# Moving the identity steps, warming, bias matrix and early weights at the start of a two-block layer on eight cores

## The chip, the cores and the metric

One Trainium2 chip, all eight of its cores, one launch. Each core computes 256 of the 2048 output tokens and holds the 1024 tokens of its batch, so every core runs the same program on its own data, and nothing passes between cores. The metric is device time in microseconds of the slowest core. The kernel before has a median of 249.41 us over 3 runs (249.08 to 249.49).

## The reference

Two layer blocks on x of shape (2, 1024, 128), each of the form x + attention(norm x) + ffn(norm x). What matters here is the first attention, whose projections the start of the kernel prepares:

```python
h = (x - mu) / jnp.sqrt(var + EPS_LN) * ln_w + ln_b
qkv = h @ qkv_w.T + qkv_b
qkv = qkv.reshape(B, N, 3, NUM_HEADS, HEAD_DIM)
...
q = q / jnp.maximum(jnp.linalg.norm(q, axis=-1, keepdims=True), EPS_NORM)
k = k / jnp.maximum(jnp.linalg.norm(k, axis=-1, keepdims=True), EPS_NORM)
attn = jax.nn.softmax(jnp.einsum('bhqd,bhkd->bhqk', q, k) * scale, axis=-1)
out = jnp.einsum('bhqk,bhkd->bhqd', attn, v)
return x + out @ out_w.T + out_b
```

Beside it the first block has a gated FFN whose weights and inputs pass through a blockwise 4-bit quantiser. The second block has linear attention with 4 heads and a mixture of 160 experts (top 8) with a shared expert.

## The kernel before

Each engine has its own program, written out by hand, and they meet at counters (semaphores). The table SCHEDULE (line 36) says at which score step each side job goes; the change does not touch it.

**Stages.** (1) Start, 0 to about 18 us: load x and the early weights, fold the norm's scale and centring into the projection weights, project all tokens, normalise the first heads. (2) First attention: 128 exponentials of 128x1024 on ScalarE (line 477), scores on TensorE (line 1068), values on TensorE (line 1082), with FFN and quantiser jobs between. (3) The experts, on TensorE (lines 1249 and 1267). The start decides when stage 2 begins.

**x.** SP issues three loads of x (line 338): 2 tiles, 2 tiles, then 4 tiles. The first two count on ld_x0, the third on ld_x1. After ld_x1, SP issues the FFN weights, `late`, the biases and the shared expert's weights (lines 342 to 347). **early** holds the transposed projection weights qkvT (384 columns) and four columns of norm parameters (tile wE). ScalarE's queue issues it as its first instruction (line 447), on ld_early.

**The identity.** GpSimd clears ident and writes its diagonal (lines 382 to 385), on ident_pool. VectorE makes ident16 from it (line 959) and centre = ident - 1/128 (line 960, centre_dve). GpSimd goes on to clear VS, the buffer of the values with their column of ones (lines 386 to 388, vs_pool). VectorE goes on to the statistics of x (line 964) and the root chain that ends in sd (line 971).

**Warming.** TensorE runs warm_up(2), two fp32 products of 512 columns on a tile of ones (line 1364), whose result nobody reads. They stand ahead of everything else on its queue.

**TensorE's order after that** (from line 1367): inputs_first_T(0) and (1) transpose x's two halves (line 1013, "x's copies" once ScalarE writes them into HT); folded_weights (line 1020) multiplies the weights by centre_w; folded_bias (lines 1027 and 1028) makes the matrix of biases BB from ln_b and bias_row; few(t) for 8 tiles (line 1036) projects the first heads; then qkv and qkv_bias (lines 1044 and 1049). folded_weights has to wait for centre_w, folded_bias for ln_b.

**ScalarE's order**, all copies through line 426: one_row; inputs(0), which writes the first half of HT; centre_w (needs early and centre); inputs(1), the second half of HT; ln_b (line 457, needs early); the copy WC of the folded weights; the copy BB; then the eight diagonal matrices SD from sd.

```python
inputs(0)
act.wait_ge(S["ld_early"], 16)
act.wait_ge(S["centre_dve"], 1)
copy(centre_w[:, :], centre[:, :], scale=cols[:, 0:1]).then_inc(S["centre_act"], 1)
inputs(1)
nc.scalar.activation(ln_b[:, :], ident[:, :], ACT.Identity, bias=cols[:, 1:2], scale=0.0)
```

In the profile PU and Hn are the names of buffers that WC, BB and SD share, and PS is the result memory of TensorE.

Of the kernel before, what the change touches and what calls it, by code (L numbers as in the profile page):

```python
# [15 lines left out]
P = 128  # L16
# [59 lines left out]
def two_block_layer_kernel(nc, x, early, late, bias, w_gate, w_up, w_down, sh_downT, experts, sel_base, outT_dram):  # L76
# [4 lines left out]
    CH = GT * P  # L81
# [67 lines left out]
    with es:  # L149
# [8 lines left out]
        def bank(k):  # L158
            return PS[:, k, :]

        VALUES_BANK, ACC_BANK = 6, 7
# [31 lines left out]
        HT = sb("HT", [P, T], F32)  # L193
# [141 lines left out]
        @block.sync  # L335
        def _(sp):
            for a, b, g in ((0, OWN, 0), (OWN, GT, 0), (GT, NT, 1)):
                sp.dma_start(X[:, a:b, :], x[P * a:P * b, :].rearrange("(p t) d -> p t d", t=b - a))\
                  .then_inc(S[f"ld_x{g}"], 16)
            sp.wait_ge(S["ld_x1"], 16)  # L340
            for n, a in enumerate((w_gate, w_up)):
                sp.dma_start(gu_raw[0:FP, FA * n:FA * n + FA, :], a.rearrange("(a p) h -> p a h", p=FP))\
                  .then_inc(S["ld_ffn"], 16)
            sp.dma_start(dn_raw[:, :], w_down).then_inc(S["ld_down"], 16)
            sp.dma_start(wL[:, :], late).then_inc(S["ld_late"], 16)
            sp.dma_start(wB[:, :], bias[3 * D:].partition_broadcast(P)).then_inc(S["ld_bias"], 16)
            sp.dma_start(shdT[:, :], sh_downT).then_inc(S["ld_shd"], 16)

            def expert_weights(n):
                if n >= WSLOTS:  # L350

                    sp.wait_ge(S["down_pe"], CHUNK // ITEM * (n - WSLOTS + 1))
                sp.dma_start(W[:, n % WSLOTS, :, :, :], experts[n]).then_inc(ld_w[n % WSLOTS], 16)

            def combine_weights(n):
                if n >= CSLOTS:

                    wait_products(sp, CHUNK // ITEM * (n - CSLOTS + 1) - 1)
                for h in range(2):
                    sp.dma_start(CB[INTER * h:INTER * h + INTER, n % CSLOTS, :, :],  # L360
                                 spread[n, h, :, :].partition_broadcast(INTER)).then_inc(ld_c[n % CSLOTS], 16)

            sp.wait_ge(S["drained"], filled_count(("qt", 1)))
            for n in range(WSLOTS):
                expert_weights(n)

            sp.wait_ge(S["drained"], filled_count(("c", 0)))
            rows = spread.rearrange("c h k n -> (c h k) n")
            for g in range(2):
                sp.dma_start(rows[HE * g:HE * g + HE, :], cwT[:, g, :]).then_inc(S["cwT_out"], 16)  # L370
            sp.wait_ge(S["cwT_out"], 32)
            for n in range(NCHUNK):
                combine_weights(n)
                if CSLOTS <= n < NCHUNK - WSLOTS + CSLOTS:
                    expert_weights(n + WSLOTS - CSLOTS)
            sp.wait_ge(S["mt_act"], 1)
            sp.dma_start(outT_dram, MT[:, :]).then_inc(S["stored"], 16)
            sp.wait_ge(S["stored"], 16)

        @block.gpsimd  # L380
        def _(pool):
            nc.gpsimd.memset(ident[:, :], 0.0)
            pool.drain()
            nc.gpsimd.affine_select(out=ident[:, :], in_=ident[:, :], compare_op=ALU.not_equal, fill=1.0,
                                    base=0, pattern=[[-1, P]], channel_multiplier=1).then_inc(S["ident_pool"], 1)
            nc.gpsimd.memset(VS[:, :, :, :], 0.0)
            pool.drain()
            nc.gpsimd.memset(VS[:, :, :, HD0], 1.0).then_inc(S["vs_pool"], 1)

            pool.wait_ge(S["k4_dve"], 1)  # L390
            for g in range(NG):
                for t in range(GT * g, GT * g + GT):
                    last = nc.gpsimd.tensor_scalar(XN[:, t, :], X[:, t, :], mv[:, t, 0:1], ir[:, 0, t:t + 1],  # L393
                                                   ALU.subtract, ALU.mult)
                last.then_inc(S["xn_pool"], 1)
            pool.drain()

            nc.gpsimd.memset(hmask[:, :], 0.0)
            pool.drain()
            for h in range(H1):  # L400
                r = slice(HD1 * h, HD1 * h + HD1)
                last = nc.gpsimd.memset(hmask[r, r], 1.0)
            last.then_inc(S["mask_pool"], 1)
            pool.drain()

            pool.wait_ge(S["exp_act"], RESIDUAL_AT)
            nc.gpsimd.tensor_tensor(X[:, :, :], X[:, :, :], XN[:, :, :], ALU.add)  # L407
            pool.drain()
            pool.wait_ge(S["drained"], filled_count(("bo", 0)))
            nc.gpsimd.tensor_tensor(X[:, :, :], X[:, :, :], OB[:, :].unsqueeze(1).broadcast_to([P, NT, D]),  # L410
                                    ALU.add).then_inc(S["res_pool"], 1)

            pool.wait_ge(S["xn1_dve"], 1)
            nc.gpsimd.tensor_tensor(RES[:, :, :], X[:, 0:OWN, :], XN1[:, :, :], ALU.add)
            pool.drain()
            nc.gpsimd.tensor_tensor(RES[:, :, :], RES[:, :, :], outb1.unsqueeze(1).broadcast_to([P, OWN, D]),
                                    ALU.add).then_inc(S["fin_pool"], 1)

            for n in range(NITEM - BY_DVE):
                pool.wait_ge(S["drained"], filled_count(("p", n)))  # L420
                weighted(pool, nc.gpsimd, n).then_inc(S["hm_pool"], 1)

        @block.scalar
        def _(act):
# [7 lines left out]
            def heads(t):  # L432
# [11 lines left out]
                copy(VS[:, t, :, 0:HD0], src[:, 2 * D:3 * D].rearrange("p (h d) -> p h d", d=HD0),  # L444
                     scale=ir[:, 1, t:t + 1]).then_inc(S["qkv_act"], 1)

            act.dma_start(wE[:, :], early).then_inc(S["ld_early"], 16)
            act.wait_ge(S["bz_dve"], 1)
            act.dma_start(bias_row[0:1, :], bias[0:3 * D].partition_broadcast(1)).then_inc(S["ld_qkvb"], 16)
            act.wait_ge(S["ident_pool"], 1)  # L450
# [2 lines left out]
            act.wait_ge(S["ld_early"], 16)  # L453
            act.wait_ge(S["centre_dve"], 1)
            copy(centre_w[:, :], centre[:, :], scale=cols[:, 0:1]).then_inc(S["centre_act"], 1)
            inputs(1)
            nc.scalar.activation(ln_b[:, :], ident[:, :], ACT.Identity, bias=cols[:, 1:2], scale=0.0)\
                .then_inc(S["lnb_act"], 1)
            act.wait_ge(S["wc_pe"], 1)
            copy(WC, bank(4)[:, 0:3 * D]).then_inc(S["wc_act"], 1)  # L460
            act.wait_ge(S["bb_pe"], 1)
# [545 lines left out]
        def _(pe):  # L1007
# [303 lines left out]
            def fill(item):  # L1311
                kind, n = item
                if kind in WORK:
                    if kind == "A":
                        second_attention(n)
                    elif kind == "warm":
                        warm_up(1)
                    return
                if kind == "h":
                    last = heads_T(n)  # L1320
                elif kind == "kt":
                    last = second_T(K4, item)
                elif kind == "qt":
                    last = second_T(Q4, item)
                elif kind == "bt":
                    last = value_bias_T()
                elif kind == "bo":
                    last = out_bias()
                elif kind == "o":
                    last = out_T(n)  # L1330
                elif kind == "w":
                    last = weights_T(n)
                elif kind == "x":
                    last = inputs_T(n)
                elif kind in ("g", "u"):
                    last = gate_up(kind, n)
                elif kind == "f":
                    last = hidden_T(n)
                elif kind == "a":
                    last = attended_T(n)  # L1340
                elif kind == "d":
                    last = down_out(n)
                elif kind == "X":
                    last = own_T()
                elif kind == "H":
                    last = twice_T(n)
                elif kind == "r":
                    last = route()
                elif kind == "s":
                    last = shared_gate()  # L1350
                elif kind == "c":
                    last = combine_T()
                elif kind == "p":
                    if n == 0:
                        shared_down()
                    last = items_gates(n)
                last.then_inc(S["filled"], 1)
                if kind == "p" and n >= DOWN_LAG:
                    items_downs(n - DOWN_LAG)

            def warm_up(n):

                for _ in range(n):
                    MM(bank(ACC_BANK), HT[:, 0:P], HT[:, 0:CH], start=True, stop=True)

            pe.wait_ge(S["warm_dve"], 1)
            warm_up(2)
            pe.wait_ge(S["ident_pool"], 1)
            inputs_first_T(0)
            inputs_first_T(1)  # L1370
# [88 lines left out]
```

## Time and profile before

| what | value |
|---|---|
| median of 3 runs | 249.41 us |
| the profiled execution's own time | 249.45 us |
| its span, slowest core (core 4) | 247.8 us |
| spans of the eight cores | 244.9 to 247.8 us |
| busy: TensorE / VectorE / ScalarE / GpSimd | 92% / 69% / 68% / 26% of the span |
| chain that ended last: TensorE / VectorE / ScalarE | 76% / 11% / 6% |

The profile is of one execution. Spans run from a core's first to its last instruction; 1.65 us of the execution's time lie outside the slowest core's span. Busy shares are averages over three stages with different limits. "Chain" rows give what ended last, followed back step by step. A matmul of fp32 data shows as two records. PE is TensorE, PEld its weight loads, DVE VectorE, ACT ScalarE, POOL GpSimd, SP the engine that only issues transfers; a q behind a name is that engine's issuing queue.

### The profile page before, as it was taken

How to read it: one execution, taken by the hardware profiler on the slowest of the kernel's cores; microseconds unless marked ns; L12 is line 12 of the kernel's file. 1: busy time of each engine (PE TensorE's matmuls, PEld its weight loads, DVE VectorE, ACT ScalarE, POOL GpSimd, SP SyncE). 2: the span in 40 equal slices, each digit the busy share in tenths (PEclk: the TensorE clock that was granted, in tenths of full speed). 3: DMA queues.
4: the chain of work that ended last, by engine and by line, in shares of the span. 5: the costliest groups of instructions: out<-in, count | busy, mean ns of one | idle time of the engine just before them, and what ended most of it. 6: DMA issues, size and time to landing. Idle time of an engine off the chain costs nothing.

```text
span 247.8 us, 4208 instructions; the slowest of 8 cores (244.9 to 247.8 us)
## 1 busy us (share of the span) xinstructions
PE 226.9 (92%) x1482; PEld 128.3 (52%) x1482; DVE 169.9 (69%) x432; ACT 167.7 (68%) x227; POOL 65.6 (26%) x62
## 2 busy tenths in 40 slices
PE   7896869989888989989998999999989999999995
PEld 3673223223222234534554744644458898887984
DVE  7786985995369729785988513695567565895452
ACT  2767968999989988789784787888853213322520
POOL 7009100000300000320004632243134626766210
PEclk9999979999999999999999999999999999999999
DMA  4610000000000000194049991651545877995000
GB/s 117 167 33 0 3 1 3 0 0 0 3 0 4 0 0 4 11 330 170 0 126 235 241 248 30 169 169 19 155 133 143 220 185 180 292 246 131 3 0 21
DMA packets 8252, 23.49 MB, mean 95 GB/s; under 512 B 1159, under 2 KB 2856, under 8 KB 8232
## 3 DMA queue, kind: packets, MB, share of 16 engines
q1 hardware_dynamic: 8086, 23.02, 35.6%
q8 instruction: 12, 0.20, 0.3%
q10 hardware_dynamic: 146, 0.20, 0.2%
q14 instruction: 8, 0.07, 0.1%
HBM read 22.92 MB, written 0.29 MB: 94 GB/s over the span
## 4 chain that ended last, share of the span: by engine, by line
PE 76%; DVE 11%; ACT 6%; issue 3%; DMA 2%; SPq 0%; DVEq 0%; ACTq 0%
PE PS L1082 20%; PE PS L1267 14%; PE PS L1249 13%; PE PS L1068 8%; ACT E L477 5%; PE PS L1179 4%; PE PS L1200 2%; DMA X<-x 2%; PE PS L1044 2%; PE PS L1152 1%; PE PS L1049 1%; PE PS L1185 1%; PE PS L1106 1%; PE PS L1305 1%; PE PS L1274 1%
## 5 line engine op out<-in xcount | busy, mean ns | idle before, releaser
L477 ACT ACTIVATE E<-PS 128x1024 f32<-128x1024 f32 x128 | 122.9, 1027 | 18.4 <-PE PS L1068 18.3
L325 POOL TENSOR_TENSOR HM<-PU,CB 128x512 f32<-128x512 f32 x37 | 47.7, 1297 | 78.3 <-DVE PU L873 56.0
L1082 PE MATMUL PS<-E,VS 128*32 128x512 f32 x512 | 62.4, 606 | 0.0
L495 ACT ACTIVATE gu_raw<-PS 128x512 f32<-128x512 f32 x40 | 23.7, 598 | 36.9 <-PE PS L1249 36.7
L873 DVE SCALAR_TENSOR_TENSOR PU<-gu_raw,PS 128x512 f32<-128x512 f32 x40 | 27.2, 685 | 28.4 <-ACT gu_raw L495 18.1
L1249 PE MATMUL PS<-XT,W 128*128 128x256 f32 x160 | 41.5, 383 | 1.2 <-DVE PU L873 1.2
L1267 PE MATMUL PS<-HM,W 128*128 128x256 f32 x160 | 40.7, 379 | 0.0
L1068 PE MATMUL PS<-QKT 32*128 32x512 f16 x256 | 33.3, 388 | 6.6 <-ACT E L477 6.0
L1249 PEld LDWEIGHTS PS<-XT,W 128*128 128x128 f32 x160 | 29.1, 190 | 7.2 <-DVE PU L873 2.5
L1267 PEld LDWEIGHTS PS<-HM,W 128*128 128x128 f32 x160 | 30.3, 190 | 4.1
L1068 PEld LDWEIGHTS PS<-QKT 32*128 32x128 f16 x256 | 8.6, 91 | 41.3 <-ACT E L477 34.7
L1082 PEld LDWEIGHTS PS<-E,VS 128*32 128x32 f32 x512 | 13.4, 110 | 27.5 <-issue 20.9
L1179 PE MATMUL PS<-guT,HT 128*128 128x352 f32 x32 | 13.5, 504 | 1.9 <-DVE QKT L751 0.8
L407 POOL TENSOR_TENSOR X<-X,XN 128x1024 f32<-128x1024 f32 x1 | 2.4, 2371 | 38.3 <-ACT E L477 38.3
L410 POOL TENSOR_TENSOR X<-X,OB 128x1024 f32<-128x1024 f32 x1 | 2.4, 2364 | 34.8 <-DVE OB L886 34.8
L393 POOL TENSOR_SCALAR XN<-X,mv,ir 128x128 f32<-128x128 f32 x8 | 6.5, 824 | 12.8 <-DVE K L697 12.8
L906 DVE COPY Gs<-PS 128x352 f32<-128x352 f32 x8 | 4.2, 522 | 8.3 <-PE PS L1179 8.3
L804 DVE SCALAR_TENSOR_TENSOR HF<-Gs,PS 128x352 f32<-128x352 f32 x8 | 4.2, 521 | 7.2 <-PE PS L1179 7.0
L1179 PEld LDWEIGHTS PS<-guT,HT 128*128 128x128 f32 x32 | 4.9, 188 | 6.8 <-issue 3.5
L488 ACT ACTIVATE TH<-Gs 128x352 f32<-128x352 f32 x8 | 4.0, 497 | 5.2 <-DVE Gs L906 5.1
L650 DVE TENSOR_SCALAR qe<-qy 128x352 int32<-128x352 int32 (+2 forms) x13 | 7.1, 581 | 0.0
L658 DVE SCALAR_TENSOR_TENSOR qy<-qe,qy 128x352 f32<-128x352 f32 (+2 forms) x13 | 7.0, 568 | 0.1
(200 smaller groups left out, 274.5 us busy)
## 6 DMA issues: line engine op xcount, KB each, us to landing
W<-experts SPq DMA_DIRECT2D x20, 512.0 KB, 6.8
CB<-spread SPq DMA_DIRECT2D x40, 256.0 KB, 6.2
wL<-late SPq DMA_DIRECT2D x1, 432.0 KB, 5.3
X<-x SPq DMA_DIRECT2D x2, 128.0 KB, 2.9
X<-x SPq DMA_DIRECT2D x1, 256.0 KB, 4.9
wB<-bias SPq DMA_DIRECT2D x1, 208.0 KB, 6.0
wE<-early ACTq DMA_DIRECT2D x1, 194.0 KB, 3.0
gu_raw<-w_gate SPq DMA_DIRECT2D x1, 176.0 KB
```

What stands on the lines that cost most here:

```text
L325: return ops.tensor_tensor(HM[:, n % HRING, :, :], PU[:, n % HRING, :, :], CB[:, c % CSLOTS, k:k + ITEM, :], ALU.mult)
L393: last = nc.gpsimd.tensor_scalar(XN[:, t, :], X[:, t, :], mv[:, t, 0:1], ir[:, 0, t:t + 1], ALU.subtract, ALU.mult)
L477: nc.scalar.activation(E[:, g % ERING, :, :], PS[:, b:b + 2, :], ACT.Exp, scale=SCALE0).then_inc(S["exp_act"], 1)
L495: nc.scalar.activation(PT[:, n % PRING, :, :], item_bank(("p", n)).rearrange("p (k n) -> p k n", k=ITEM), ACT.Tanh, scale=0.5).then_inc(S[ ...
L650: sent(k, TS(e.bitcast(I32), y.bitcast(I32), 0x7F800000, None, ALU.bitwise_and))
L658: sent(k, STT(y, e, MAGIC, y, ALU.mult, ALU.add))
L873: STT(PU[:, n % HRING, :, :], PT[:, n % PRING, :, :], 1.0, src, ALU.add, ALU.mult)\
L1068: last = MM(bank(2 * BUFFER[g] + u % 2), KT[r, n, P * k:P * k + P], QT[r, n, CH * c:CH * c + CH], start=True, stop=True)
L1082: last = MM(PS[32 * c:32 * c + 32, VALUES_BANK, :], VS[:, k, HG * n + c, :], E[:, u // 2 % ERING, u % 2, :], start=(k == 0), stop=(k == NT ...
L1179: return MM(o[:, 0:I0], XQT[:, P * t:P * t + P], guT[:, w, :], start=True, stop=True)
L1249: last = MM(o[:, OT * i:OT * i + OT], expert_weights(j, GATE), XT[:, :], start=True, stop=True)
L1267: last = MM(acc, expert_weights(ITEM * n + i, DOWN), HM[:, n % HRING, i, :], start=False, stop=False, skip_group_check=True)
```

## The change

Four edits. GpSimd waits for VectorE's centre before it clears VS. The second warming product has 256 columns in place of 512 (768 columns in all). ScalarE computes ln_b ahead of inputs(1). The load of early leaves ScalarE's queue and becomes SP's fourth, behind the three of x and ahead of the wait for ld_x1. The warm branch in `fill` changes its argument only; no entry of the table calls it.

```diff
--- before.py
+++ after.py
@@ -337,6 +337,7 @@
             for a, b, g in ((0, OWN, 0), (OWN, GT, 0), (GT, NT, 1)):
                 sp.dma_start(X[:, a:b, :], x[P * a:P * b, :].rearrange("(p t) d -> p t d", t=b - a))\
                   .then_inc(S[f"ld_x{g}"], 16)
+            sp.dma_start(wE[:, :], early).then_inc(S["ld_early"], 16)
             sp.wait_ge(S["ld_x1"], 16)
             for n, a in enumerate((w_gate, w_up)):
                 sp.dma_start(gu_raw[0:FP, FA * n:FA * n + FA, :], a.rearrange("(a p) h -> p a h", p=FP))\
@@ -383,6 +384,7 @@
             pool.drain()
             nc.gpsimd.affine_select(out=ident[:, :], in_=ident[:, :], compare_op=ALU.not_equal, fill=1.0,
                                     base=0, pattern=[[-1, P]], channel_multiplier=1).then_inc(S["ident_pool"], 1)
+            pool.wait_ge(S["centre_dve"], 1)
             nc.gpsimd.memset(VS[:, :, :, :], 0.0)
             pool.drain()
             nc.gpsimd.memset(VS[:, :, :, HD0], 1.0).then_inc(S["vs_pool"], 1)
@@ -444,7 +446,6 @@
                 copy(VS[:, t, :, 0:HD0], src[:, 2 * D:3 * D].rearrange("p (h d) -> p h d", d=HD0),
                      scale=ir[:, 1, t:t + 1]).then_inc(S["qkv_act"], 1)
 
-            act.dma_start(wE[:, :], early).then_inc(S["ld_early"], 16)
             act.wait_ge(S["bz_dve"], 1)
             act.dma_start(bias_row[0:1, :], bias[0:3 * D].partition_broadcast(1)).then_inc(S["ld_qkvb"], 16)
             act.wait_ge(S["ident_pool"], 1)
@@ -453,9 +454,9 @@
             act.wait_ge(S["ld_early"], 16)
             act.wait_ge(S["centre_dve"], 1)
             copy(centre_w[:, :], centre[:, :], scale=cols[:, 0:1]).then_inc(S["centre_act"], 1)
-            inputs(1)
             nc.scalar.activation(ln_b[:, :], ident[:, :], ACT.Identity, bias=cols[:, 1:2], scale=0.0)\
                 .then_inc(S["lnb_act"], 1)
+            inputs(1)
             act.wait_ge(S["wc_pe"], 1)
             copy(WC, bank(4)[:, 0:3 * D]).then_inc(S["wc_act"], 1)
             act.wait_ge(S["bb_pe"], 1)
@@ -1314,7 +1315,7 @@
                     if kind == "A":
                         second_attention(n)
                     elif kind == "warm":
-                        warm_up(1)
+                        warm_up(2 * P)
                     return
                 if kind == "h":
                     last = heads_T(n)
@@ -1360,11 +1361,11 @@
 
             def warm_up(n):
 
-                for _ in range(n):
-                    MM(bank(ACC_BANK), HT[:, 0:P], HT[:, 0:CH], start=True, stop=True)
+                MM(bank(ACC_BANK), HT[:, 0:P], HT[:, 0:CH], start=True, stop=True)
+                MM(bank(ACC_BANK)[:, 0:n], HT[:, 0:P], HT[:, 0:n], start=True, stop=True)
 
             pe.wait_ge(S["warm_dve"], 1)
-            warm_up(2)
+            warm_up(2 * P)
             pe.wait_ge(S["ident_pool"], 1)
             inputs_first_T(0)
             inputs_first_T(1)
```

On SP's queue, from the start of the kernel, before:

```order
L338 DMA X<-x 128x256 x2
L338 DMA X<-x 128x512
L342 DMA gu_raw<-w_gate 88x4x128 [waits ld_x1]
L342 DMA gu_raw<-w_up 88x4x128
L344 DMA dn_raw<-w_down 128x352
```

and with the change:

```order
L338 DMA X<-x 128x256 x2
L338 DMA X<-x 128x512
L340 DMA wE<-early 128x388
L343 DMA gu_raw<-w_gate 88x4x128 [waits ld_x1]
L343 DMA gu_raw<-w_up 88x4x128
```

The early weights now stand fourth on SP's queue; everything behind them keeps its place.

On ScalarE, from its first instruction to the copy BB (the two rows PU<-PS are WC and BB), before:

```order
L447 DMA wE<-early 128x388
L449 DMA bias_row<-bias 1x384 [waits bz_dve]
L426 ACT_TABLE_LOAD
L426 ACTIVATE one_row<-ident 128x128 [waits ident_pool]
L426 ACTIVATE HT<-PS 128x512 [waits hT_pe]
L426 ACTIVATE centre_w<-centre,wE 128x128 [waits centre_dve,ld_early]
L426 ACTIVATE HT<-PS 128x512 [waits hT_pe]
L457 ACTIVATE ln_b<-ident,wE 128x128
L426 ACTIVATE PU<-PS 128x384 [waits wc_pe]
L426 ACTIVATE PU<-PS 128x384 [waits bb_pe]
```

and with the change:

```order
L450 DMA bias_row<-bias 1x384 [waits bz_dve]
L428 ACT_TABLE_LOAD
L428 ACTIVATE one_row<-ident 128x128 [waits ident_pool]
L428 ACTIVATE HT<-PS 128x512 [waits hT_pe]
L428 ACTIVATE centre_w<-centre,wE 128x128 [waits centre_dve,ld_early]
L457 ACTIVATE ln_b<-ident,wE 128x128
L428 ACTIVATE HT<-PS 128x512 [waits hT_pe]
L428 ACTIVATE PU<-PS 128x384 [waits wc_pe]
L428 ACTIVATE PU<-PS 128x384 [waits bb_pe]
```

The load of early is gone from ScalarE, and ln_b has moved from behind the second copy of x to ahead of it, so that it no longer stands behind a wait for TensorE's transposes.

## Rows read from the trace of the kernel before

**Rows 1.** Spans and mean granted TensorE clock, by core

```profile
core 1: 245.2 us, clock 1.000
...
core 3: 247.0 us, clock 0.993
core 4: 247.8 us, clock 0.993
core 5: 245.9 us, clock 0.993
```

**Rows 2.** Chain of waits, core 4, 0 to 20 us: start us, us, what

```profile
1.63 4.94 DMA X<-x
...
6.62 0.67 PE PS L1013 x4
...
7.31 0.60 ACT HT L426
7.91 0.30 ACT ln_b L457
...
8.25 0.91 PE PS L1027 x2
9.16 0.65 PE PS L1028 x2
9.81 1.70 PE PS L1036 x16
```

**Rows 3.** Instructions in time, core 4, start to 16 us: start us, us, what

```profile
0.73 1.32 SPq L338 DMA_DIRECT2D X<-x  x3
...
1.45 3.78 PE L1364 MATMUL PS<-HT 128*128 128x512 f32 x4 [1.45 <-DVE HT L956]
1.45 3.51 POOL L386 MEMSET VS<- 128x4096 f32 x1
...
1.79 3.31 DVE L960 TENSOR_SCALAR centre<-ident 128x128 f32<-128x128 f32 x1
...
5.03 0.85 DVE L964 BATCH_NORM_STATS2 stats<-X 128x6 f32<-128x128 f32 x4
5.08 0.32 POOL L388 MEMSET VS<- 128x128 f32 x1
...
6.61 0.39 ACT L426 ACTIVATE centre_w<-centre,wE 128x128 f32<-128x128 f32 x1
...
15.19 0.37 ACT L426 ACTIVATE VS<-PS,ir 128x128 f32<-128x128 f32 x1
```

**Rows 4.** Transfers by line, core 4: count, KB each, us from issue to landing

```profile
wL<-late SPq DMA_DIRECT2D x1, 432.0 KB, 5.3
X<-x SPq DMA_DIRECT2D x2, 128.0 KB, 2.9
X<-x SPq DMA_DIRECT2D x1, 256.0 KB, 4.9
...
wE<-early ACTq DMA_DIRECT2D x1, 194.0 KB, 3.0
```

**Rows 5.** Instructions in time, core 1, ScalarE

```profile
6.02 0.39 ACT L426 ACTIVATE centre_w<-centre,wE 128x128 f32<-128x128 f32 x1
```

**Rows 6.** Chain of waits, core 1

```profile
8.79 1.70 PE PS L1036 x16
```

**Rows 7.** Transfers by line, core 1

```profile
X<-x SPq DMA_DIRECT2D x1, 256.0 KB, 3.5
```

**Rows 8.** Chain of waits, core 3

```profile
9.08 1.70 PE PS L1036 x16
```

**Rows 9.** Transposes of x on TensorE, core 1, then core 5

```profile
4.88 1.04 PE L1013 MATMUL PS<-ident,X 128*128 128x128 f32 x8
...
5.02 2.00 PE L1013 MATMUL PS<-ident,X 128*128 128x128 f32 x8
```

**Rows 10.** Stretch of core 4: busy us by engine, clock (PEclk), DMA share, GB/s

```profile
34.00:36.00 2.00, 2.00 (x18) 0.71 (x19) 1.35 (x4) 0.49 (x1) 0.00 (x0) 0.50 0.00 0
```

## The prediction

> **What bounds the kernel now.** I read the spans of the cores first. Core 4 is the slowest at 247.8 us, core 1 has 245.2 us, core 3 247.0 us [rows 1]. The profiled execution took 249.45 us, 1.65 us more than core 4's span and 0.04 us above the median of the runs, so I reckon against 249.45 and take the result as the median too. About 0.2%, 0.5 us, is what a measurement of this kernel can tell from no change.
>
> The change works in the first 10 us only, so the next view is core 4's chain of waits there [rows 2]. It is one line of dependences: the third load of x is issued at 1.63 us and lands 4.94 us later, at 6.57; its transposes take 0.67 us, the second copy HT 0.60, ln_b 0.30, and then the two halves of the bias matrix (0.91 and 0.65 us) stand on TensorE ahead of the first heads' projection, which begins at 9.81 us. That moment, "few", is the hinge: from there on the chain is TensorE back to back (1.70 us, and more behind it).
>
> Does a shift of few reach the end? Compare cores of one execution. Few begins at 8.79 us on core 1 [rows 6], 9.08 on core 3 [rows 8], 9.81 on core 4 [rows 2]. Cores 3 and 4 differ by 0.73 us in few and by 0.8 us in span [rows 1, 2, 8]: the shift is carried whole. Cores 1 and 3 differ by 0.29 us in few and by 1.8 us in span. The rest, 1.5 us, goes with TensorE's granted clock: core 1 has a mean of 1.000, core 3 of 0.993, and core 4, with 0.993 as well, shows 0.50 in 34 to 36 us, which is 1.2 of 2.4 GHz [rows 1, 10]. Core 5 has the same mean of 0.993 and yet only 245.9 us [rows 1], so its half-clock stretch must fall where it costs little. So I forecast core 4's kind of core, and count a moved few one for one.
>
> **The change, part by part.**
>
> *VS cleared behind centre.* The clearing (3.51 us from 1.45) and VectorE's centre (3.31 us from 1.79) run side by side and end together at 5.0 to 5.1 us [rows 3]. A step of 128x128 that takes 3.3 us is one that was held. With GpSimd waiting, I estimate centre done by 2.3 us: a step of this size takes 0.37 to 0.39 us on ScalarE [rows 3], and there are two on VectorE from about 1.7. That is worth nothing by itself: its reader centre_w ran at 6.61 us, behind the first copy of x [rows 3]. What it removes is a limit: centre would otherwise hold VectorE until 5.1 us. The new wait costs GpSimd some 0.8 us: clearing ends at 2.3 + 3.5 = 5.8, the ones at about 6.2, and the first reader is the ScalarE copy into VS at 15.19 us [rows 3]. Nine microseconds of cover; behind the wait on GpSimd stands nothing else before 18 us. The clearing now lies beside VectorE's statistics. Bounds for these: no delay (0.85 us for four while the 0.32 us clearing ran [rows 3]), or held until 5.8 us, 0.8 us later than now. Held, they would end at 6.7, about when the second half of x lands, so a delay of at most 0.1 us on the root chain, which has more slack than that before the diagonal matrices are used. Cost zero.
>
> *Warming of 768 columns.* Two products of 512 columns take 3.78 us from 1.45 [rows 3]. Dropping 256 of 1024 columns saves a quarter of the streaming, about 0.87 us, so TensorE is free at 4.2 to 4.3 us. SP issues x's three loads from 0.73 us on, 0.45 us apart (1.32 us for the three [rows 3], the third at 1.63 [rows 2]), so the second goes out at 1.18 and, with the 2.9 us of its row [rows 4], lands at 4.1. The first transposes start 0.8 us sooner and the first copy HT is done by about 5.9. Nothing on core 4's chain gains, as that went through the second half of x; on cores such as 1 and 3, where x was early, it lifts the old limit.
>
> *ln_b ahead of the second copy, early fourth on SP.* These two go together. Old: few = landing of x + 3.24 us (6.57 to 9.81) [rows 2]. New: once early has landed at E, ScalarE runs centre_w and ln_b back to back, and TensorE runs folded weights and both bias halves back to back. Core 1 shows that pattern already: centre_w began at 6.02 us, few at 8.79 [rows 5, 6], 2.77 us, all three products included. With 0.03 us from landing to start, few = E + 2.80. The second copy (0.60) and WC's copy fit beside the bias products: by these rows WC's product is done some 1.4 us after E, and few comes 1.4 us after that.
>
> So all hangs on E. Before, early landed 3.0 us after its issue at the start of ScalarE's queue [rows 4] and was not used until 6.6. Now it goes out one issue behind x's third load, at 2.08. Bounds: 3.0 us as in its own row gives E = 5.1; the 5.3 us of `late`, the fourth in its own series on SP [rows 4], gives 7.4; x's third load took 4.9 us on core 4 and 3.5 on core 1 [rows 4, 7], which gives 7.0 and 5.6. For the slowest core I take another reading. The four loads carry 128 + 128 + 256 + 194 = 706 KB, and all of it had landed by 6.57 us. In the new order the same 706 KB go out, with early last and x's third load no longer sharing with it; the last byte should land when the last byte landed, 6.57, and x sooner, between core 1's 5.1 and that. I take E = 6.5, a little under it, since the quick cores pull that way. The Trainium skill (DMA: Bandwidth & Descriptors, "Queues, rings and completion order") says that SP's and ScalarE's queues are rings on the same 16 engines, served in turns. By that rule the move only reorders the bytes: E near 6.57, gain 0.4. The latency row by itself would give 7.0 and a gain of nothing.
>
> *Sum.* few = 6.5 + 2.80 = 9.30 against 9.81: a gain of 0.51 us. 249.45 - 0.5 = 248.95, which I give as **248.9 us**. With E from 5.6 to 7.4 the gain runs from 1.4 to -0.4; the far bound of 5.1 would make it 1.9.
>
> *What else moves.* SP issues the weights behind ld_x1 sooner, as x lands; they join the tail of early, which is ahead of them on the queue. ScalarE's queue is free of one issue of 0.4 us before its table load; nothing waits there. The biases' product needs bias_row, issued at 1.8 us as before.
>
> **The rivals.**
>
> *B, early lands early.* Without two queues contending, x and early are both in by 5.6 to 6.0 us, as x was on core 1 (1.63 + 3.5 = 5.1) [rows 7]. few = 8.4 to 8.8 on the slowest core, gain 1.0 to 1.4, 248.0 to 248.4 us. For it: core 1 and core 3 show quick landings in the same execution. Against: core 4's did not, and the slowest of eight counts.
>
> *C, early is the new wait, nothing gained.* Early, issued some 1.3 us later and last in line, lands at 6.9 to 7.4. Gain 0.1 to -0.4, 249.35 to 249.85 us.
>
> *D, the clock rises later (slower).* What the clock does at the start can be read from the transposes: eight take 1.04 us on core 1 and 2.00 us on core 5 [rows 9]. Core 5 is still at half clock at 7 us, after TensorE had been occupied from 1.45 us with hardly a gap. Now TensorE has less to do: it pauses from about 5.2 to the landing of x, and from about 6.6 until folded weights can start at 7.1. If the clock stays at 1.2 GHz through folded weights and the bias halves, each of the three (0.65 us [rows 2]) takes 0.65 us more, +1.95 us, and up to 1.7 us more if few is caught too [rows 2]. On a core of core 5's kind (245.9 us [rows 1]) that gives 247.4, which hides under core 4's kind. It decides once it meets a core with the late half-clock stretch, or pushes one into it (another 1.5 us): 249.45 - 0.5 + 1.95 = 250.9, or 245.9 + 1.65 - 0.5 + 1.95 + 1.5 = 250.5 us. A partial one (one product at half clock) gives 249.7 to 250.2. For it: a quarter of the warming is gone exactly where the clock is undecided on some cores. Against: few cores are that late. By the Trainium skill (TensorE: Matmul & The Clock Gate, "What's actually happening") the throttled clock is the default and activity releases it, so fewer columns can only delay the release: that rule stands behind this rival.
>
> *E, the half-clock stretch at 34 us spares every core.* Then the slowest loses 1.5 us more: about 247.4 us. Core 4 showed it [rows 10] and core 3's time speaks for it, so it needs luck on all eight.
>
> **How the numbers follow.** Forecast (gain 0.2 to 0.8, E about 6.2 to 6.8): 0.42. B 0.20, C 0.16, D 0.17, E 0.05. Half of the forecast's case lies beyond 0.5 us. Faster by over 0.2%: 0.21 + 0.20 + 0.05 = 0.46. Within: 0.21 + 0.13 of C = 0.34. Slower: 0.03 + 0.17 = 0.20. The range takes in the forecast, B whole, C, and the lower half of D: 248.0 to 250.6 us; left out are E and the upper half of D, 0.13. The likeliest case's own range is 248.6 to 249.3.
>
> **What would show it.** Right: centre ends near 2.3 us; the first transposes begin near 4.3; centre_w begins within 0.1 us of early's landing, ln_b right behind it; folded weights and both bias halves without a gap; few begins 2.8 us after early lands, near 9.3 on the slowest core and 0.5 earlier than its fellow before; and the first exponential moves with it. Wrong: early landing later than 7 us (C) or before 6 on all cores (B); records of lines 1020 to 1028 twice as long on some core (D); statistics of x held until GpSimd's clearing ends; or few earlier and the end not, which would mean that something behind few does not follow it.

## The result and the profile after

The changed kernel takes 250.07 us, the median of 22 runs (249.2 to 251.32), against 249.5 us (248.09 to 249.88, 22 runs) for the kernel before. The ratio is 1.004, with a 95% interval of 1.0025 to 1.0054: slower by 0.4%, outside what the measurement leaves open. (The ratios of this document are formed from the single runs and are not quotients of medians: here the two medians give 1.0023, the two means 1.0039.) In a few executions of the experiments one die ran at a lower granted clock and took some per cent longer; the medians below include these, the ratios and mean spans do not. The forecast was 248.9 us, 0.2% faster, so the time moved the other way. The result lies in the stated range of 248.0 to 250.6 and comes from the rival called D, the clock that rises later.

The profiled execution took 250.67 us. The spans of four of its cores, with the mean granted clock of TensorE:

```profile
core 0: 246.2 us, clock 0.991
core 1: 245.7 us, clock 1.000
...
core 3: 248.9 us, clock 0.993
...
core 7: 246.0 us, clock 0.993
```

One core is 1.8 us above the next slowest (247.1 us, core 5). Before, the slowest was core 4 with 247.8, and core 3 had 247.0 [rows 1]. The other six stand at or below the 247.0 us of core 2. So the question is what core 3 has that they have not.

Its chain of waits at the start (start us, us, what) is the counterpart of [rows 2] and [rows 8]:

```profile
1.64 4.29 DMA X<-x
...
7.09 1.51 PE PS L1021 x2
...
10.87 1.70 PE PS L1037 x16
```

The first heads' projection, "few", begins at 10.87 us. Before it began at 9.08 on this core [rows 8] and at 9.81 on core 4 [rows 2]. The landing of x is not the cause: 1.64 + 4.29 = 5.93 us, 0.6 us sooner than core 4's before. The same stretch, instruction by instruction in time (start us, us, engine, line, operation, what it had waited for):

```profile
1.72 0.16 DVE L960 CAST ident<-ident 128x128 f16<-128x128 f32 x1
1.80 0.21 DVE L961 TENSOR_SCALAR centre<-ident 128x128 f32<-128x128 f32 x1
...
2.07 3.51 POOL L388 MEMSET VS<- 128x4096 f32 x1 [0.56 <-DVE centre L961]
...
4.05 0.87 DVE L965 BATCH_NORM_STATS2 stats<-X 128x6 f32<-128x128 f32 x4 [2.04 <-DMA X<-x]
...
4.17 1.07 PE L1014 MATMUL PS<-ident,X 128*128 128x128 f32 x4
...
5.98 1.12 PE L1014 MATMUL PS<-ident,X 128*128 128x128 f32 x4 [0.73 <-DMA X<-x]
...
6.44 0.40 ACT L428 ACTIVATE centre_w<-centre,wE 128x128 f32<-128x128 f32 x1 [0.56 <-DMA wE<-early]
6.75 0.39 ACT L457 ACTIVATE ln_b<-ident,wE 128x128 f32<-128x128 f32 x1
...
6.99 1.62 PE L1021 MATMUL PS<-wE,centre_w 128*128 128x384 f32 x2
...
8.40 1.49 PE L1028 MATMUL PS<-wE,ln_b 128*128 128x384 f32 x2
...
9.68 1.19 PE L1029 MATMUL PS<-bias_row,one_row 128*128 128x384 f32 x2
```

Down to ln_b everything is as the forecast had it. Centre ends at 2.01 us and the clearing runs behind it. Statistics of x take 0.87 us beside that clearing, so they are not held. Transposes begin at 4.17, 0.85 us sooner than the 5.02 of core 5 in [rows 9]. early was issued at 2.10 and lands at about 6.4, and centre_w and ln_b run back to back. Then the three products of TensorE take 1.62, 1.49 and 1.19 us. On core 7 of the same execution the same lines read:

```profile
4.32 1.08 PE L1014 MATMUL PS<-ident,X 128*128 128x128 f32 x4
5.72 0.66 PE L1014 MATMUL PS<-ident,X 128*128 128x128 f32 x4 [0.31 <-DMA X<-x]
6.73 0.88 PE L1021 MATMUL PS<-wE,centre_w 128*128 128x384 f32 x2 [0.35 <-ACT centre_w L428]
7.45 0.81 PE L1028 MATMUL PS<-wE,ln_b 128*128 128x384 f32 x2
8.09 0.81 PE L1029 MATMUL PS<-bias_row,one_row 128*128 128x384 f32 x2
8.74 1.87 PE L1037 MATMUL PS<-PU,HT 128*128 128x64 f32 x16
```

Read the two together. Four transposes take 1.08 us at the lower clock level, 1.2 GHz, and 0.66 at the upper, 2.4 GHz. Core 7 rises between its two groups of four; core 3 does not and is still low in the bias halves at 8 to 10 us. From the start of folded weights (L1021) to few is 2.01 us on core 7 (6.73 to 8.74), as forecast, and 3.72 us on core 3 (6.99 to 10.71). Views of instructions in time put few 0.16 to 0.17 us ahead of the chain of waits, which has 10.87 here; the counts below all use instructions in time.

The granted clock by windows can't be used for this: it reads 1.00 on every core before 12 us, also where products take twice their time, since the trace has no clock record yet and the view counts such a stretch as full speed. The first record of a core is one at full speed, and where it starts tells the rise: 10.45 us on core 3, 5.42 on core 7, between 5.1 and 6.5 us on all cores but core 3. The durations above fit this on both cores.

Before and after on core 3, few went from 8.91 to 10.71 us in that view, +1.80, and the span from 247.0 to 248.9 us, +1.9: the delay is carried whole. Core 3 also shows the late half-clock stretch, as core 4 did before [rows 10], and as core 3 did itself (clock 0.62 in 32 to 34 us, 0.52 in 34 to 36), so that this is no part of its +1.9. By windows (busy us of PE, PEld, DVE, ACT, POOL, then granted clock, DMA share, GB/s):

```profile
32.00:34.00 2.00, 0.36 (x8) 0.07 (x4) 1.97 (x3) 2.00 (x3) 0.00 (x0) 1.00 0.00 0
34.00:36.00 2.00, 1.40 (x12) 0.89 (x12) 1.34 (x5) 0.40 (x1) 0.00 (x0) 0.59 0.00 0
36.00:38.00 2.00, 2.00 (x16) 0.52 (x16) 1.86 (x6) 1.75 (x2) 0.00 (x0) 0.56 0.01 4
```

TensorE has 0.36 us of work in the window from 32 us, and the clock in the next two is 0.59 and 0.56 of full speed. Core 3 pays for both, the late release at the start and this stretch. (A mean clock of 0.993 doesn't by itself mean this stretch: core 5 before has its half clock at 24 to 28 us, 0.61 and 0.54 in the two windows of 2 us.)

Finally the transfers, as in [rows 4] (count, KB each, us from issue to landing):

```profile
X<-x SPq DMA_DIRECT2D x2, 128.0 KB, 2.7
X<-x SPq DMA_DIRECT2D x1, 256.0 KB, 4.3
...
wE<-early SPq DMA_DIRECT2D x1, 194.0 KB, 4.3
```

early took 4.3 us where its own row before gave 3.0 on core 4 (3.4 on core 3), and x's third load 4.3 where it was 4.9 on core 4 (4.0 on core 3). The landing at about 6.4 us is what the reading by bytes had given (6.5).

### The profile page after: what moved, and what is told of

Its sections match the earlier page's. It is cut to its first block, busy times and chain, and to the rows that moved or that the text cites. A ratio compares the mean times of both kernels' runs of the same rounds, so it can differ in the third digit from the quotient of the medians.

```text
span 248.9 us, 4208 instructions; the slowest of 8 cores (245.7 to 248.9 us)
## 1 busy us (share of the span) xinstructions
PE 228.0 (92%) x1482; PEld 129.4 (52%) x1482; DVE 167.0 (67%) x432; ACT 167.9 (67%) x227; POOL 65.8 (26%) x62
## 4 chain that ended last, share of the span: by engine, by line
PE 76%; DVE 10%; ACT 7%; issue 3%; DMA 2%; SPq 0%; DVEq 0%; ACTq 0%
PE PS L1083 20%; PE PS L1268 14%; PE PS L1250 13%; PE PS L1069 8%; ACT E L478 6%; PE PS L1180 4%; PE PS L1201 2%; DMA X<-x 2%; PE PS L1045 2%; PE PS L1153 1%; PE PS L1050 1%; PE PS L1186 1%; PE PS L1107 1%; PE PS L1306 1%; PE PS L1275 1%
```

## The experiments

Three theories, by the letters that the expectations use. **W**: the missing 256 columns of warming let TensorE's clock rise late on some cores; nothing else in the change costs time. **P**: what delays the rise is the pause that the change opens on TensorE between the transposes and folded weights, because early now lands last. **S**: an earlier start brings more cores into the late half-clock stretch at 32 to 38 us. A late release is told by folded weights and the bias halves at twice their time, with few beyond 10 us. Each ratio is to the kernel before, run beside it on the same chip, whose median was 249.34 us in the first group, 249.45 in the second and 249.14 in the third.

### Full warming in the changed kernel

```diff
-            warm_up(2 * P)
+            warm_up(CH)
```

> The changed kernel with its warming put back to 1024 columns; all else as changed. Theory W (the missing 256 columns let the half clock last longer on single cores, +2 us there): that loss goes, the gain of the earlier first-heads projection (0.4 to 0.8 us) stays; ratio 0.996 to 0.999 against before, and no core with line 1021's records near 1.6 us in the profile. Rival P (the pause before the folded weights, made by the late early weights, is what delays the clock, whatever the warming): still slower, 1.002 to 1.005. Rival S (the half-clock stretch at 32 to 37 us now catches more cores): 1.000 to 1.003, since only the shift decides.

249.38 us, ratio 0.9997 (0.9983 to 1.0012). No core of the profiled execution has a late release: few lies at 8.70 to 9.16 us. Five of eight have the late half-clock stretch. The loss is gone, but there is no gain in its place.

### Short warming alone, in the kernel before

```diff
-            warm_up(2)
+            warm_up(2 * P)
```

The body of warm_up changes with it, as in the change itself.

> The kernel before with warming of 768 columns alone. Theory W: slower than before, 1.004 to 1.008, as the clock is released later on single cores and nothing is gained on the slowest. Rival P: same as before, 0.999 to 1.001, since the second transposes, ln_b and the early weights lie as before. Rival S: same.

249.83 us, ratio 1.0033 (1.0015 to 1.0051). One part of the change, by itself, gives nearly the whole of its loss. Five of eight cores release late. Core 1 of it, TensorE in time:

```profile
5.05 1.94 PE L1013 MATMUL PS<-ident,X 128*128 128x128 f32 x8 [0.67 <-DMA X<-x]
7.20 1.62 PE L1020 MATMUL PS<-wE,centre_w 128*128 128x384 f32 x2 [0.21 <-ACT centre_w L426]
8.61 1.49 PE L1027 MATMUL PS<-wE,ln_b 128*128 128x384 f32 x2
9.89 1.30 PE L1028 MATMUL PS<-bias_row,one_row 128*128 128x384 f32 x2
```

The first idle stretch ahead of the transposes is 0.67 us, put down to x; with 1024 columns the warming fills it up to 5.02 us [rows 9]. Here early lands as before, so P's pause from a late early is absent, and the release is still late.

### early back on ScalarE's queue

```diff
-            sp.dma_start(wE[:, :], early).then_inc(S["ld_early"], 16)
...
+            act.dma_start(wE[:, :], early).then_inc(S["ld_early"], 16)
```

> The changed kernel with the early weights back at the head of ScalarE's queue. Theory W: the warming is still short, but TensorE's pause before the folded weights shrinks by 0.4 us or more and goes in part to x's second half; between 1.000 and 1.005. Rival P: the delay of the clock goes and so does the loss, 0.995 to 0.999; x's third load lands at 5.1 to 6.6 us again.

249.75 us, ratio 1.0018 (1.0001 to 1.0035). Two cores release late (few 11.07 and 10.46 us). It is still slower than before, as W has it, where P had a gain. The loss is smaller than the 1.004 of the change, but the two intervals overlap, so this run alone doesn't say that early's place costs nothing.

### Small products between the transposes

```diff
             inputs_first_T(0)
+            filler(1)
             inputs_first_T(1)
+            filler(2)
```

filler(n) issues n products of the identity with itself, 128 columns each, into a bank that nobody reads at that time.

> The changed kernel with one 128-column product behind the first transposes and two behind the second, of the identity with itself, read by nobody: 768 + 384 columns in all, with the last ones in TensorE's pause. Theory W (columns before the release) and rival P (no pause) both: the release is in time on nearly every core, and the folded weights start as early or up to 0.3 us later on cores where early lands quickly; 0.996 to 0.999. Rival S: 1.000 to 1.003, unchanged from the changed kernel's 1.004 or a little under it.

249.29 us, ratio 1.0002 (0.9988 to 1.0015), no late release, few at 8.53 to 9.62 us. Work on TensorE in the gap repairs the release as the 256 columns do. It doesn't gain either. On a core with a low clock the products themselves stand ahead of folded weights: on core 4 they run from 6.91 us, folded weights begin at 7.68, and few at 9.62.

### The late half-clock stretch taken away, in the kernel before

```diff
 def heads_T(n):
+    if n == 1:
+        for _ in range(8):
+            MM(free_bank(("h", n))[:, 0:P], ident[:, :], ident[:, :], start=True, stop=True)
     pe.wait_ge(S["q4_dve"], 2)
```

> The kernel before with eight 128-column products of the identity (1.7 us at full clock) in TensorE's idle time of 31.3 to 33.5 us, ahead of the transposes of the second heads; nobody reads them. If the half-clock stretch at 32 to 37 us follows that idle time and costs its cores 1.5 us (rival S's premise): no core shows it in the profile, the spans of the slow kind fall by 1.5 us, ratio 0.993 to 0.996. If the stretch comes from something else: 1.000, or up to 1.002 where the products hold up the transposes.

248.47 us (6 runs), ratio 0.9956 (0.9938 to 0.9973). Core 0, TensorE in time, then by windows:

```profile
31.13 0.40 PE L1068 MATMUL PS<-QKT 32*128 32x512 f16 x4
31.45 2.05 PE L1124 MATMUL PS<-ident 128*128 128x128 f32 x16
33.76 0.38 PE L1106 MATMUL PS<-ident,Q 128*128 128x128 f16 x4 [0.26 <-DVE K L697]
```

```profile
32.00:34.00 2.00, 1.74 (x19) 1.58 (x18) 1.97 (x6) 1.56 (x2) 0.00 (x0) 1.00 0.00 0
34.00:36.00 2.00, 2.00 (x27) 0.71 (x24) 1.68 (x5) 0.90 (x1) 0.00 (x0) 1.00 0.02 4
```

The kernel before waits there for VectorE's K; on core 3 the transposes behind that wait read:

```profile
32.80 0.58 PE L1106 MATMUL PS<-ident,Q 128*128 128x128 f16 x4 [2.24 <-DVE K L697]
```

The eight products fill 2.05 us of it. On four of the eight cores a wait of 0.25 to 0.26 us is left behind them, so there they cost nothing; on the four others the transposes follow right behind, and a small delay isn't excluded. The clock stays at full speed where core 3 above had 0.59. None of the eight cores has the late stretch; the mean span of all cores over all runs falls from 246.53 to 245.85 us. As a kernel time that is worth 249.45 - 248.47 = 0.98 us of the slowest core.

### Both kinds of products in the changed kernel

The edits of the last two experiments, on the changed kernel.

> The changed kernel with the three fillers of e4 at the start and the eight of e5. If theory W and the premise of S both hold, the earlier first-heads projection shows at last: 0.990 to 0.995, and faster than e5 by 0.3 to 0.7 us. If the two are the same thing counted twice: like e5.

248.66 us, ratio 0.998 (0.9961 to 0.9999), few at 8.64 to 9.43, no late stretch. The foretold gain over the eight products alone (0.3 to 0.7 us) isn't there: their ratio was 0.9956, with an interval that overlaps this one.

### The three other parts one by one, in the kernel before

ln_b alone moved ahead of the second copy:

```diff
-            inputs(1)
             nc.scalar.activation(ln_b[:, :], ident[:, :], ACT.Identity, bias=cols[:, 1:2], scale=0.0)\
                 .then_inc(S["lnb_act"], 1)
+            inputs(1)
```

> The kernel before with ln_b ahead of the second copy of x alone. Core 4's chain before ran through x's third load, its transposes, the copy and ln_b; with early landed long before, the bias matrix no longer waits for x: first-heads projection at 9.0 to 9.2 us instead of 9.3 to 9.6 on cores where x lands late. Theory W: 0.998 to 1.000, no late release of the clock. Rival S: up to 1.001.

249.05 us, ratio 0.9977 (0.9963 to 0.9992), few at 8.72 to 9.22. This is a gain, and the largest of the four parts.

GpSimd's wait alone:

```diff
+            pool.wait_ge(S["centre_dve"], 1)
             nc.gpsimd.memset(VS[:, :, :, :], 0.0)
```

> The kernel before with GpSimd's wait for centre alone. Centre done by 2.1 us as in the changed kernel, but its reader waits for the first copy of x, which waits for the warming: all theories 0.999 to 1.001. The statistics of x start at 4.1 us instead of 5.0; if that mattered to the chain, 0.998.

249.37 us, ratio 0.9995 (0.9983 to 1.0008), few at 9.05 to 9.88: nothing, as costed.

early alone on SP's queue:

```diff
+            sp.dma_start(wE[:, :], early).then_inc(S["ld_early"], 16)
...
-            act.dma_start(wE[:, :], early).then_inc(S["ld_early"], 16)
```

> The kernel before with early fourth on SP alone (warming 1024, ln_b behind the second copy). The second half of x lands at 5.0 to 6.0 us instead of up to 6.6, early at 5.9 to 6.5, before centre_w starts at 6.6: first-heads projection at 9.1 to 9.3 us on all cores, instead of up to 9.9. Ratio 0.998 to 1.000. If rival S is real (an earlier start meets more late half-clock stretches), 0.999 to 1.001 with more than half of the cores in the late stretch.

249.5 us, ratio 1.0008 (0.9991 to 1.0026), few at 9.15 to 9.67. x and early have landed by 6.6 us, and the 1024 columns still hold the first transposes until 5.02 us. No late release here either, so early landing last doesn't delay it by itself.

### Combinations

The ln_b move and the eight products, on the kernel before:

> The two edits that were faster alone: ln_b ahead of the second copy, and the eight products ahead of the second heads' transposes. If their gains are independent (0.9977 and 0.9956): 0.992 to 0.995, the best so far.

248.26 us, ratio 0.9963 (0.994 to 0.9987), few at 8.46 to 9.41, mean span 245.29 against 246.25 us. The lowest mean span of all, and faster than both kernels of this case. By the ratio it can't be told from the eight products alone (0.9956).

Full warming and the eight products, on the changed kernel:

> e1 (the changed kernel with 1024 columns of warming) plus the eight products. Rival S says that e1's gain at the start (projection at 9.0 to 9.2) was eaten by more late half-clock stretches; without these it must show: 0.991 to 0.995, like e10. If e1's gain was lost elsewhere: like e5, 0.9956 or more.

248.98 us, ratio 0.999 (0.9975 to 1.0004). No late release, no late stretch, few at 8.79 to 9.37. It was to be as fast as the last one, if the late stretches alone had eaten the gain. Its mean span is 245.68 us, 0.39 more, while the intervals of the two ratios overlap. It differs from that one by early's queue and GpSimd's wait, and of these neither did anything alone (0.9995 and 1.0008).

The eight products on the changed kernel as it is, with its 768 columns:

> The changed kernel as it is plus the eight products: late stretches gone, late release of the clock left. Theory W by itself: slower than e11 by 0.2 to 0.6%, ratio 0.996 to 1.000, with runs whose slowest core stands 1.5 to 2 us above its other cores. If the late release alone were harmless: like e11.

249.27 us, ratio 1.0014 (0.9998 to 1.0031). Five of eight cores release late. Core 5:

```profile
7.29 1.62 PE L1021 MATMUL PS<-wE,centre_w 128*128 128x384 f32 x2
8.71 1.49 PE L1028 MATMUL PS<-wE,ln_b 128*128 128x384 f32 x2
```

It has no half-clock stretch later on at all, and few at 10.89 us. Its span is 247.6 us, 1.3 us under core 3 of the changed kernel. The late release seems to cost here too, 1.0014 against 0.999 with full warming, though the intervals overlap; without the late stretch the worst core of the profiled execution is less far out (248.2 us, core 6).

### More profiled executions of both kernels, to count cores

The same two kernels again, all eight cores read.

> A second look at the kernel before, for counts over cores: how many release the clock late (folded weights and the bias halves at twice their duration), how many have the half-clock stretch at 32 to 37 us. Rival S: 3 of 8 in the late stretch as in the first look; without S, 4 to 6 of 8. Theory W: no late release.

> A second look at the changed kernel. Theory W: 1 to 4 of 8 cores release late, first-heads projection at 10.5 to 11 us there and 8.6 to 9.0 on the others. Rival S: 6 or more of 8 in the late stretch.

> A third look at the kernel before, for the same counts: rival S 3 of 8 cores in the late stretch, without S 4 to 6; theory W no late release.

> A third look at the changed kernel, for the same counts: theory W 1 to 4 of 8 cores with a late release, rival S 6 or more in the late stretch.

With the two first profiles that makes 24 cores of each kernel:

| 24 cores each | before | change |
|---|---|---|
| late release (few beyond 10 us) | 0 | 6 |
| few on the other cores, us | 8.63 to 9.64, mean 9.28 | 8.58 to 9.17, mean 8.82 |
| few on the late ones, us | none | 10.61 to 10.91, mean 10.77 |
| first rise of the clock, us | 4.3 to 7.4 (23 with a record) | 10.0 to 10.9 on the late six, 5.0 to 7.1 on the others |
| half-clock stretch at 32 to 38 us | 12 | 19 |

The six are core 3 in the first execution, cores 1, 4 and 5 in the second, 0 and 2 in the third: no fixed core. All kernels with 1024 columns together, the 24 cores of before and eight of each of seven experiments, have no late release on 80 cores. All with 768 columns and no products at the start (the change, short warming alone, early back on ScalarE, the change with the eight products) have 18 on 48. The clock records part the two kinds with nothing between: 4.3 to 7.6 us on every core of the 80 that has a record (76), 9.4 to 11.1 us on the 17 of the 18 that have one.

## Why the prediction was wrong

**What held.** The steps ahead of TensorE's products came as costed. Centre at 2.01 us (foretold 2.3), the clearing hidden, the statistics not delayed, the first transposes near 4.2 us (4.2 to 4.3), early landing at about 6.4 (6.5), centre_w and ln_b back to back behind it, few (in the chain) 2.7 to 2.8 us after early on five of the seven cores with a normal clock; on cores 4 and 0 it was 3.0 and 3.1, where the first copy of x still stood ahead of centre_w. The gain was foretold as 0.51 us; on the 18 normal cores the mean few moved by 9.28 - 8.82 = 0.46 us. The four bounds on early's landing also sorted themselves: neither its own row of 3.0 us nor the 5.3 us of `late` was near, while counting the bytes up to the moment at which the old ones had all landed was.

**The price of rival D held.** The sum there was three products, each 0.65 us longer, +1.95 us. Late cores against normal ones: 10.77 - 8.82 = 1.95 us. That the two agree to the digit is partly luck. From the start of folded weights to few the late cores take 3.70 us against 2.03, 1.67 us more, as the last of the three products is in part at full clock (1.19 us on core 3); the other 0.28 us is a later start of folded weights (7.07 against 6.80). The time given, 250.5 to 250.9 us for a late release on a core that also has the late stretch, is met by 250.67 us in the first profiled execution; the median of 250.07 lies below it.

**The step that failed is D's weight.** It stood as "Against: few cores are that late", with a chance of 0.17. That counted cores as if one were drawn. 6 of 24 cores are late, and the time is that of the slowest of eight. If a quarter of the cores is late, each independently of the others (an assumption that three executions can't test), 1 - 0.75 to the eighth = 0.90 of all executions have one or more; each of the three profiled ones had. Nor did it need a core that meets a rare stretch: 19 of 24 cores have the late half-clock stretch, five of the six late ones among them. The gain made the same slip the other way round: 0.46 us on three cores in four does nothing for a maximum over eight. The mean few over all 24 cores is 9.31 us after and 9.28 before, so on the mean the two cancel; on the maximum they don't. Over the timed runs, 5 of 97 executions of the kernel before (the three groups together) had a core at 248.2 us or more (5 of 776 cores); of the change 12 of 22 had (18 of 176 cores).

**Nor did the gain of 0.5 us show where no core was late.** With full warming the changed kernel has a mean few of 9.03 us, 0.25 sooner than before, and not 0.46: on three of its eight cores the transposes, at the low clock, start at 5.02 us behind the warming, so that folded weights begin at 7.15 and few at 9.16. So a part of the 0.46 us came with the short warming, which also brings the loss. And the 0.25 us don't show in the time (0.9997).

The row that could have told is in [rows 9]. On core 5 the eight transposes took 2.00 us, all at 1.2 GHz, until 7.02. The row of folded weights behind them, on that core before:

```profile
7.15 0.99 PE L1020 MATMUL PS<-wE,centre_w 128*128 128x384 f32 x2
```

It took 0.99 us against 0.88 on most cores, and the core's first clock record starts at 7.38 us. So the clock on that core rose only inside the first product that matters, with 1024 columns of work in front. Taking 256 columns away from exactly there should have been priced as a chance per core, and then for eight of them. The Trainium skill (TensorE: Matmul & The Clock Gate, "What's actually happening") says that the throttled clock is the default and that activity releases it. The runs agree on each side: less work gave 18 late releases on 48 cores, and added columns or small products gave none, on 80 and on 16 cores.

**The late half-clock stretch was oversized.** It stood at 1.5 us, from two cores' spans. Of the 24 cores before, the twelve with the stretch have a mean span of 246.78 us and the twelve without 245.67, 1.1 us apart. Taking it away from every core gave 0.98 us on the kernel's time.

**Which part of the change did it.** W is shown: the short warming alone brings the loss, and the full warming in the changed kernel takes it away. What the runs don't separate is whether the columns as such are wanted, or the idle time that they leave ahead of the two groups of transposes (0.67 us in the second experiment, 0.73 on core 3 of the change) is what delays the rise: the full warming and the small products both fill it. P falls, by the experiments on early's place: the late release is there with early on ScalarE, and absent with early on SP and 1024 columns. S stays open. The counts, 12 of 24 before and 19 of 24 after, lean its way; but the kernel with GpSimd's wait, whose few is as before, had 6 of 8, the one with early on SP 7 of 8 and the one with ln_b moved, which starts earlier, 4 of 8.

**What stays open besides.** The changed kernel with full warming has few some 0.2 us or more sooner than before and its time is 0.9997 of it, and with the eight products 0.999, where the ln_b move gives 0.9977 and 0.9963. In the last pair early's move to SP, or GpSimd's wait beside it, goes with 0.39 us more of mean span (245.68 against 245.29, each from 246.25). Part of that may lie in few, whose mean over the eight profiled cores is 9.17 against 8.91 us. In the pair without the eight products it is 9.03 against 9.00, and early's move alone left the mean span as it was (246.19 against 246.25). So whether the move costs anything, and by what way, stays open.

## What to carry to other kernels

Before taking warming work off TensorE, read on every core when its clock rises relative to the first product on the path, and multiply: a thing that befalls one core in four, by chance and independently, befalls nine executions in ten of a program on eight, while a gain on three cores in four is worth little until the fourth has it. When a kernel is bound by its slowest core, look for what only the slow cores show. Here that was an idle stretch of TensorE at 32 us behind which the clock fell; eight products of no use to anyone, put into it, gained 0.4% (0.9956), where the best of the four parts of the change gained 0.2% (0.9977) and the four together lost 0.4%.

## What the runs showed of the hardware beyond that

Two readings were not expected. First, the step that makes centre: 3.31 us beside GpSimd's clearing [rows 3], 0.21 us ahead of it, a factor of 16, while statistics of the same tile size in four pieces took 0.85 to 0.87 us with and without the clearing beside them. Second, the same kind of hold comes in the middle of the program, and depends on a tenth of a microsecond. In the kernel before, VectorE and GpSimd in time around 129 us, on core 5:

```profile
129.26 1.30 POOL L325 TENSOR_TENSOR HM<-PU,CB 128x512 f32<-128x512 f32 x1 [20.40 <-DMA CB<-spread]
...
129.44 1.14 DVE L571 SCALAR_TENSOR_TENSOR it_<-it_ 128x4 f32<-128x4 f32 x1
```

and on core 7:

```profile
129.35 0.17 DVE L571 SCALAR_TENSOR_TENSOR it_<-it_ 128x4 f32<-128x4 f32 x1
...
129.58 2.52 POOL L325 TENSOR_TENSOR HM<-PU,CB 128x512 f32<-128x512 f32 x2 [20.83 <-DMA CB<-spread]
```

A step of four elements takes 0.17 us when it comes ahead of GpSimd's product and 1.14 when it comes 0.18 us behind its start: it ends at 130.58, with the product at 130.56. The cores were 0.1 us apart; the next step of ScalarE is then 1.07 us apart (131.97 and 130.90). Core 7 meets such a hold too, but later (line 577, 1.15 us from 130.97), when ScalarE's step has begun. The Trainium skill (SBUF — State Buffer, "Who interferes with whom") says that VectorE and GpSimd share a pair of ports, which is an exclusive lock, and that a VectorE instruction with two SBUF inputs contends with a GpSimd instruction that reads SBUF. These rows agree with it: the step, which reads two inputs, is as long as what was left of GpSimd's. A difference of 0.1 us between two cores has thus become one of 1.07 us, and their spans are 1.0 us apart (245.9 and 244.9); that this hold is the whole reason is not shown.
